# Second attention of a fused four-block kernel: exponential table, minima, residual and bias products, and last weighings in another order

**Trace summary.** One profiled execution on the slowest core, in us unless ns is written; L12 is line 12 of the kernel. 1 busy time (PEld: TensorE's weight loads), 2 busy tenths in 40 slices (PEclk: granted clock), 3 DMA queues, 4 the chain that ended last, 5 costly groups with the idle time before them and its releaser, 6 DMA issues.

```text
span 151.0 us, 3106 instructions; the slowest of 8 cores (149.7 to 151.0 us)
## 1 busy us (share of the span) xinstructions
PE 141.1 (93%) x1171; PEld 119.7 (79%) x1171; DVE 73.7 (49%) x234; ACT 70.9 (47%) x223; POOL 80.1 (53%) x108
## 2 busy tenths in 40 slices
PE   7969789999999999999999899899996999999993
PEld 7835558677898999999988895678754999999971
DVE  2529996656633452444286449556624642232211
ACT  3114668898941241302035454686663653244330
POOL 1525897799940689598011109999931199500000
PEclk9999999999999999999999999999999999999999
DMA  4999999999999960000039992710000000000001
GB/s 66 201 316 290 331 317 338 338 321 349 310 325 312 316 256 7 4 0 0 0 125 293 286 345 103 271 48 0 0 4 0 0 0 0 0 4 0 0 0 35
DMA packets 5166, 22.31 MB, mean 148 GB/s; under 512 B 672, under 2 KB 1568, under 8 KB 3488
## 3 DMA queue, kind: packets, MB, share of 16 engines
q1 hardware_dynamic: 5152, 22.13, 45.9%
HBM read 21.99 MB, written 0.13 MB: 147 GB/s over the span
## 4 chain that ended last, share of the span: by engine, by line
PE 74%; DMA 12%; DVE 5%; ACT 3%; SPq 3%; issue 2%; ACTq 0%
PE ps L761 12%; DMA fuse_place<-in_w 12%; PE ps L540 7%; PE ps L781 7%; PE ps L477 5%; PE ps L485 5%; PE ps L549 3%; PE ps L697 3%; PE ps L703 3%; PE ps L427 3%; PE ps L676 3%; PE ps L662 3%; PE ps L640 2%; PE ps L436 2%; PE ps L449 2%; PE ps L772 2%
## 5 line engine op out<-in xcount | busy, mean ns | idle before, releaser
L1461 POOL TENSOR_TENSOR mlp_low<-mlp_place,high 128x704 fp32r<-128x704 f32 x12 | 20.3, 1688 | 1.0
L1465 POOL TENSOR_TENSOR rs<-ve,negh 128x1 f32<-128x1 f32 x11 | 6.5, 595 | 24.4 <-DVE ve L1078 11.8
L1444 DVE SCALAR_TENSOR_TENSOR rope_place<-SG,cw,ps 128x176 f32<-128x176 f32 x16 | 6.3, 397 | 17.3 <-ACT SG L1040 17.3
L1459 POOL TENSOR_SCALAR high<-mlp_place 128x704 fp32r<-128x704 f32 x12 | 9.4, 780 | 9.5 <-PE ps L619 6.0
L1040 ACT ACTIVATE SG<-ps,rs 128x176 f32<-128x176 f32 x18 | 7.1, 407 | 14.1 <-PE ps L761 14.1
L781 PE MATMUL ps<-fuse_place,QT 128*128 128x256 f32 (+1 forms) x50 | 12.2, 381 | 0.1
L1513 POOL TENSOR_TENSOR bacc<-bacc,btmp 128x256 f32<-128x256 f32 x15 | 11.3, 754 | 1.2
L540 PEld LDWEIGHTS ps<-HT,mlp_place 128*128 128x128 f32 x96 | 11.0, 192 | 0.1
L540 PE MATMUL ps<-HT,mlp_place 128*128 128x128 f32 x96 | 11.0, 275 | 0.0
L761 PE MATMUL ps<-high,HThi 128*128 128x352 f32 x36 | 9.9, 357 | 0.6 <-ACT HThi L1033 0.6
L1005 ACT ACTIVATE P<-ps,l1m 128x256 f32<-128x256 f32 x16 | 7.4, 469 | 6.5 <-DVE l1m L1371 6.4
(11 more groups left out here) (220 smaller groups left out, 356.1 us busy)
## 6 DMA issues: line engine op xcount, KB each, us to landing
fuse_place<-in_w SPq DMA_DIRECT2D x4, 1158.0 KB, 15.5
mlp_place<-in_w SPq DMA_DIRECT2D x4, 1056.0 KB, 13.2
mlp_place<-in_w SPq DMA_DIRECT2D x3, 768.0 KB, 26.9
mlp_place<-in_w SPq DMA_DIRECT2D x4, 512.0 KB, 23.6
fuse_place<-in_w SPq DMA_DIRECT2D x2, 1024.0 KB, 12.9
fuse_place<-in_w SPq DMA_DIRECT2D x1, 1152.0 KB, 6.4
moe_place<-in_w SPq DMA_DIRECT2D x1, 1056.0 KB, 19.3
fuse_place<-in_w SPq DMA_DIRECT2D x1, 1056.0 KB, 8.9
```

Of the source, the lines that this page charges most:

```text
L1459: x.tensor_scalar(high, unit_w(u), 1.0, 0.0, ALU.mult, ALU.add).then_inc(*mark("high"))
L1461: x.tensor_tensor(low, unit_w(u), high.bitcast(F32), ALU.subtract).then_inc(*mark("split", u))
```

**Starting point.**

| quantity | value |
|---|---|
| time, median of 2 runs | 152.76 us |
| profiled execution, its own time | 152.78 us |
| its span (slowest core) | 151.0 us |
| spans of the 8 cores | 149.7 to 151.0 us |
| granted TensorE clock of the cores | 0.997 to 1.0 |
| TensorE (PE) matmul busy | 141.1 us, 93% |
| weight loads of TensorE (PEld) | 119.7 us, 79% |
| VectorE (DVE) busy | 73.7 us, 49% |
| ScalarE (ACT) busy | 70.9 us, 47% |
| GpSimd (POOL) busy | 80.1 us, 53% |
| chain that ended last | PE 74%, DMA 12%, DVE 5%, ACT 3% |

**Computes.**

```python
x = x + L0_attn(layernorm(x)); x = x + L0_ffn(layernorm(x))
x = x + L1_attn(layernorm(x)); x = x + L1_ffn(layernorm(x))

def L1_attn(hidden):                     # hidden (b, 256, 256)
    c_kv = lin(hidden, W_DKV); c_q = lin(hidden, W_DQ)          # 64 and 192 wide
    k, v, q = lin(c_kv, W_UK), lin(c_kv, W_UV), lin(c_q, W_UQ)  # 16 heads of 128
    scores = einsum('bqhd,bkhd->bhqk', q, k) / sqrt(128)
    probs = softmax(scores)
    attn = einsum('bhqk,bkhd->bqhd', probs, v)
    return lin(attn, W_O)                                       # 256 wide
```

**Patch.** The dummy exponential that brings the table is issued after `latent(0)` instead of ahead of `turn_copy(3, 0)`. VectorE takes the minima of pair 0 ahead of the last `queries_low`. The signals of biases (`l1b`) and exponentials (`l1e`) go per head instead of per pair. On TensorE the products of residual and biases leave their place ahead of the pairs: the first pair's output now starts bank 2, the bias product stands ahead of the last weighing and the residual product behind it. For pairs 6 and 7 the weighing of the pair before comes ahead of the turning. The final wait for `rest` falls away.

```diff
@@ tensor: l1_turn
         def l1_turn(j):
-            e.wait_ge(*at("l1e", j))
             if j == 0:
+                e.wait_ge(*at("cn", 0))
+                e.wait_ge(*at("fn", 6))
+            else:
+                e.wait_ge(*at("l1e", j, 1))
+            if j == 1:
                 e.wait_ge(*at("cn", 1))
-                e.wait_ge(*at("fn", 6))
             if j >= 2:
                 e.wait_ge(*at("pn", j - 2))
             for i in range(2):
+                e.wait_ge(*at("l1e", j, i))
                 for kc in range(2):
@@ tensor: l1_out and the two products
         def l1_out(j):
             e.wait_ge(*at("ut", j))
-            x.matmul(bank[2][:, 0:257], UT[j % 2][:, :], NTW[:, j, :], start=False, stop=j == 7,
+            if j == 0:
+                e.wait_ge(*at("rrn"))
+            x.matmul(bank[2][:, 0:257], UT[j % 2][:, :], NTW[:, j, :], start=j == 0, stop=j == 7,
                      skip_group_check=True).then_inc(*mark("l1o", j))
 
-        def l1_rest():
-
-            e.wait_ge(*at("rrn"))
+        def l1_biases():
+            e.wait_ge(*at("bsum"))
+            x.matmul(bank[2][:, 0:257], ones[:, :], baccw[:, :], start=False, stop=False, skip_group_check=True)
+
+        def l1_residual():
             e.wait_ge(*at("xsum"))
-            x.matmul(bank[2][:, 0:257], ident, XW[:, 0, :], start=True, stop=False, skip_group_check=True)
-            e.wait_ge(*at("bsum"))
-            x.matmul(bank[2][:, 0:257], ones[:, :], baccw[:, :], start=False, stop=False, skip_group_check=True).then_inc(*mark("rest"))
+            x.matmul(bank[2][:, 0:257], ident, XW[:, 0, :], start=False, stop=False, skip_group_check=True)
 
         l1_score(0)
         l1_score(1)
         fuse_vo(7)
-        l1_rest()
         for j in range(8):
+            if j >= 6:
+                l1_weigh(j - 1)
             l1_turn(j)
-            if j >= 1:
+            if 1 <= j < 6:
                 l1_weigh(j - 1)
             l1_turn_shares(j)
             if j + 2 < 8:
                 l1_score(j + 2)
             if j >= 1:
                 l1_out(j - 1)
+        l1_biases()
         l1_weigh(7)
+        l1_residual()
         l1_out(7)
@@ scalar
-        x.activation(l1m[:, 0, 0:1], e2[:, 1, 0:1], ACT.Exp).then_inc(*mark("table"))
         turn_copy(3, 0)
         fuse(7)
         e.wait_ge(*at("cq"))
...
         latent(0)
+
+        x.activation(l1m[:, 0, 0:1], e2[:, 1, 0:1], ACT.Exp).then_inc(*mark("table"))
@@ scalar: l1_exp
-            e.wait_ge(*at("l1b", j))
             if j >= 3:
                 e.wait_ge(*at("l1t", j - 3))
             for i in range(2):
+                e.wait_ge(*at("l1b", j, i))
                 p = x.activation(PB[j % 3][:, i, :], ...)
-            p.then_inc(*mark("l1e", j))
+                p.then_inc(*mark("l1e", j, i))
@@ vector
         queries_low(1, 0)
-        queries_low(1, 1)
...
-                p = x.tensor_scalar(l1m[:, j, 4 + i:5 + i], l1m[:, j, i:i + 1], bk, bk, ALU.add, ALU.subtract)
-            p.then_inc(*mark("l1b", j))
+                x.tensor_scalar(l1m[:, j, 4 + i:5 + i], l1m[:, j, i:i + 1], bk, bk, ALU.add, ALU.subtract).then_inc(*mark("l1b", j, i))
 
         def l1_share(j):
-            e.wait_ge(*at("l1e", j))
+            e.wait_ge(*at("l1e", j, 1))
...
         l1_least(0)
+        queries_low(1, 1)
         l1_least(1)
         latent(1)
@@ vector, ahead of the layer norm that follows
         e.wait_ge(*at("l1o", 7))
-        e.wait_ge(*at("rest"))
```

**After the run.** Change in run time: +0.4%.

The changed kernel takes 153.32 us (median of 43 runs, 152.52 to 172.46) beside 152.58 us for the kernel before (median of 42 runs, 152.13 to 172.83). The ratio is 1.004, with a 95% interval of 1.0028 to 1.0052: slower by 0.4%, and outside the predicted range.

What follows compares the result with a forecast made beforehand. TensorE was taken to set the pace nearly everywhere, so only its idle stretches and the delays causing them could be won. Gains of 0.5 + 0.3 + 0.1 = 0.9 us gave 151.85 us, range 151.3 to 152.5 us.

Steps and rivals of the forecast that it cites:

- The table load, moved out of the way of a copy: Before the query latents' product: without the 1.28 us load it follows the fusing product directly, 0.5 us gained; load hidden later.
- The minima of pair 0 ahead of a low query, and the signals per head: Second attention's start: 0.7 us plus 0.2 us earlier first exponential, of which about 0.3 us survive VectorE's work for pair 1.
- The end: Last pairs of the second attention: moved residual and bias products plus reordered weighings together give 0.1 us gain.
- the bias product at 0.3 us: At the end of the second attention: its slot of about 0.43 us lies on the path, estimated cost 0.3 us.
- The residual's step: At the end: the residual product's slot of about 0.43 us fits the 0.39 us the last output product waits for VectorE.
- the weighings ahead of the turnings: Last two pairs: VectorE's scaling runs under a turning instead of stopping TensorE, estimated gain 0.4 us.
- The three other terms: Gains forecast before the query latents' product, at the first pairs and at the end: 0.5 + 0.3 + 0.1 = 0.9 us.
- The experts behind: The part after the second attention: bound by TensorE, it just shifts, with no gain or loss of its own.
- The rival, 153.4 us: Both products at the end cost 0.87 us in full, table load delays queries, early gains lost; no separate chance given.

**Why the prediction was wrong.**

The main cause of the measured slowdown is the granted TensorE clock. The change moved the residual and bias products from their place ahead of the second attention's first pair to its end, and TensorE then stood idle for 0.72 and 0.83 us around the first turning of probabilities. In 116 of 312 core spans the mean clock was 0.989. On the slowest core of the profiled execution that is a clock of 0.50 from about 95 to 98.3 us, and it costs such a core 1.5 us. The time is that of the slowest of 8 cores, and in each of the 39 executions at least one had this low mean. Shown by experiment: with the same two products issued once more in the gap, as unused work, the kernel fell from 0.4% slower than before to 0.35% faster (ratio 0.9965, 0.9935 to 0.9995), and 4 of 80 core spans instead of 116 of 312 had a low mean clock, none in the profiled execution at this place; with nothing but the products moved, the kernel before became 1.0% slower (ratio 1.0104, 1.0054 to 1.0153), with 31 of 48 core spans at a low mean clock against 6 of 160 in the kernel before on the same chip.

Point by point:

- **The table load, moved out of the way of a copy: 0.5 us forecast.** Right. The query latents' product starts 0.47 us earlier (24.61 to 24.14 us after the first feed-forward product), and behind the moved load ScalarE still waits 0.43 us for the queries. The Trainium skill, page "ScalarE: Activation LUTs", section "What ACT_TABLE_LOAD costs", has about 1283 ns for the load. This case's 1.28 us agree. The same section of the Trainium skill adds a drain of about 1380 ns. Here the load starts 0.02 us behind the instruction ahead of it in the kernel before, and the dummy exponential begins 0.02 us behind the load in both, so the measurement goes against a full drain here.
- **The minima of pair 0 ahead of a low query, and the signals per head: 0.3 us forecast.** The size came near, 0.45 us in all; the mechanism held in part. Counted from the first score, the first exponential starts 0.79 us earlier (about 0.9 us forecast), and the reciprocal of pair 0, behind the minima of pair 1 on VectorE, is not earlier but 0.25 us later. Even so the output of pair 0 comes 0.24 us earlier, because the turning of pair 0 no longer waits for the second tile of latents and is done before that reciprocal; the prediction did not name this wait. Another 0.21 us come by the output of pair 4: the turning of pair 2 holds the chain for 0.64 us before and 0.44 us after.
- **The end, 0.1 us forecast as a gain.** Wrong. From the output of pair 4 to the mean for the norm that follows, the kernel takes 6.70 us before and 7.17 us after. The prediction let the residual product vanish in the 0.39 us in which the last output product waits for VectorE, and put the bias product at 0.3 us. The residual's step was right: from the start of the last weighing to the mean it is 1.79 us in the changed kernel and 1.79 us with the two products put back at their old place. So the bias product costs the whole difference between these two kernels, 0.43 us instead of 0.3 us. The larger miss is the 0.4 us with which the weighings ahead of the turnings were credited; with the products put back, this order gave 6.75 us for the stretch against 6.70 us before, no gain. In the kernel before, VectorE's scaling (L1383) stood in the chain of waits on core 2, behind the weighing (L697) and ahead of the output product (L703):

```profile
109.03 0.61 PE ps L697 x8
...
109.67 0.30 DVE UT L1383
...
110.01 0.70 PE ps L703 x2
110.71 0.59 PE ps L676 x4
```

  The same place in the chain of the changed kernel on core 2:

```profile
107.06 0.59 PE ps L701 x8
107.65 0.59 PE ps L680 x4
108.24 0.37 PE ps L687 x4
108.60 0.63 PE ps L709 x2
...
111.49 0.43 PE ps L714 x2
111.92 0.59 PE ps L701 x8
112.51 0.63 PE ps L718 x2
113.14 0.48 PE ps L709 x2
```

  No link there is VectorE's any more, so that wait was taken off, as forecast. But the turned shares (L687, 0.37 us), which before ran while VectorE's scaling was waited for, now stand in the chain themselves. From the weighing of pair 5 to that of pair 6 TensorE took 2.27 us before (108.96 to 111.23), 0.17 us of it idle, and takes 2.26 us after (106.99 to 109.25), with no idle time. I had counted the waits removed and not the longer steps in their place. Why these steps are longer was not tested.
- **The clock, absent from the prediction.** This is the step that turned the sign. The prediction said that the two products "used idle time of TensorE ahead of the first exponential" and counted their leaving it as free: it had no term for what TensorE's clock does when nothing fills the wait. The three other terms together gave 0.47 us of gain at full clock instead of 0.9; the range would have held that. With the 1.5 us of a core at half clock the sum is 1.03 us of loss on such a core. The median rose by 0.74 us, less than that. A likely reason, not tested: the slowest core before is the latest of all eight, and after it is the latest among those that were hit.
- **The experts behind, forecast to just shift.** Right. On core 2 it is 36.26 us from the mean for the norm to the end of the span, before and after.
- **The rival, 153.4 us.** The prediction named as the strongest way to end slower that both products are paid in full at the end, with 0.87 us, and that the table load delays the queries. That came near the measured time by luck: the load was hidden, and the products cost half of that, 0.43 us.

**What to carry to other kernels.**

Ahead of moving work out of a stretch in which TensorE waits, look at what the stretch would be without it: here two useful products took about 1.06 us of a wait of 2.09 us, and taking them away cost more (1.5 us on a hit core) than all that the rest of the change gained (about 0.9 us). Where such a hole can't be closed, unused products in it can pay; here they paid about 0.75% of the time (ratio 1.004 without them, 0.9965 with them, each to the kernel before on its own chip), and the useful ones in the same place paid at least as well (0.9942). On several cores a penalty that hits each core only in some executions still sets nearly every time, so look at the granted clock of every core, and at full-clock cores alone for what a change does by itself.

**What the runs showed of the hardware.**

- TensorE's short, split idle time already goes with a lost clock: 0.72 and 0.83 us with 0.8 us of turning between them, in 2 of 8 cores of the profiled execution, and by the mean clock of 0.989 in 116 of 312 core spans, whose place in the span is not on record. With 2.09 us in one piece it was lost in 5 of 8 cores, and 31 of 48 spans have a low mean. The kernel before, with 1.03 us in one piece, lost it in none of the 8 cores of its profiled execution at this place, and 6 of 160 spans have a low mean. With the first of the two holes filled, and 0.83 us left, it was lost in none of 8, and 4 of 80 spans have a low mean.
- With the same instructions in the same order, some cores are hit and some not, in each execution others. The Trainium skill, page "TensorE: Matmul & The Clock Gate", section "What's actually happening", says that the number of products which one kernel runs at the low clock at its start differs from run to run. Here a difference of this kind appears in the midst of a kernel, behind 90 us at full clock.
- The cost of one hit is nearly constant: 1.49 to 1.55 us at the output of pair 0, on all seven hit cores of the two profiled executions (the changed kernel, and the kernel before with only the products moved).
